# A graph network and a graph attention over 64 graphs: written-out engine programs, with masks, second norm, hW row and softmax sums moved

## The chip, the cores and the metric

The kernel runs on one core of a Trainium2 chip. The metric is device time in microseconds (us) of one execution, taken as the median of several runs. A core has five engines that each work through their own program in order and meet at semaphores: TensorE (PE in the rows; PEld is its weight loading), VectorE (DVE), ScalarE (ACT), GpSimd (POOL) and SyncE (SP), which here only issues DMAs.

## The reference, cut to what matters

There are 64 graphs of 128 nodes with 128 features, an integer matrix `adj` for each, and two layers, each with a norm in front and a residual behind.

```python
def reference(x, adj, ...):
    h = jnp.maximum(_layernorm(x, axis=-1), 0.0)
    x = x + _L0_gnn_ref(h, nodemask, adj, ...)     # relational layer
    h = jnp.maximum(_layernorm(x, axis=-1), 0.0)
    x = x + _L1_gnn_ref(h, adj, ...)               # attention layer
    return x

# relational layer, for each of three directions:
#   h = x @ W.T ; g = h @ Wg.T
#   out += einsum('bnmr,bmrd->bnd', adj == rel, (h + b) * sigmoid(g + bg))
#   then relu(out)
# attention layer:
#   h = x @ W.T + W_b ; q = h @ Q.T + Q_b ; k = h @ K.T + K_b
#   e = q @ k.T / sqrt(128) ; e = where(e >= 0, e, 0.2 * e)
#   e = where(adj == 0, -1e9, e) ; a = softmax(e) ; out = relu(a @ h)
```

The inputs drawn hold only 0 and 1 in `adj`. Then only the third direction, relation 1 with the matrix `adj` transposed, adds anything. Both kernels compute that case and look on the way whether a larger entry occurs; if so a second, general program runs after the first (`on_flag`). It does not run with these inputs.

## The kernel before

Four graphs form a group, side by side in 512 columns; there are 16 groups. Weights are folded once at the start: `w_hg` gives value and gate of the relational layer at once, `w_v` and `v_bias` stand for the product of Q and K, so that the scores are h1T times vT, and `w_hw` gives hW (128 columns) with one more column, the slope term that the leaky ReLU needs.

For a group g the steps are: statistics of x (VectorE, `first_norm_stats`), mean to 1/deviation (GpSimd, `inverse_deviation`, a power of -0.5), the norm itself (VectorE, `first_norm`, L477), four transposes into the bank `b_v` (L603), a ReLU to SBUF (ScalarE), `gates_products` into `b_hg` (a bias product by the tiles `spread` and `parts`, L621, then one product for each graph, L623), tanh (ScalarE), `gated_values` (VectorE, L524), `relational_sum` (L655) against a one-hot mask that GpSimd made from `adj` (`one_hot`, L315), `residual` giving x1 (VectorE, L534). Then the second layer: statistics of x1, 1/deviation, `second_norm` (VectorE, L477 again), transposes into `b_h1`, ReLU, `v_product` into `b_v` (L665), `hw_product` into `b_hg` (a bias product L675, then L677), both moved to SBUF by ScalarE (L390 and L409), `scores_product` into `b_e`, where a product of a diagonal `masker` and GpSimd's mask (L305) adds a huge negative number first (L688, L690). VectorE makes `steep` (L509) and the logits with their maximum (L514) graph by graph; ScalarE takes exponentials with an accumulator as the softmax sum (L427); four transposes into `b_pT`, a copy to SBUF (L417), `weighted_sum` into `b_pv` (L702), a ReLU scaled by the reciprocal of the sums (`attention`, L377), the add of x1 (GpSimd, L324; VectorE for the last group, L567) and the store.

Each engine runs a slot program: `tensor_slot`, `vector_slot`, `scalar_slot`, `pool_slot` list the steps of slot c, each for its own group (c - 3 to c + 2). The function `slots` writes the first and last slots out and runs the middle ones in a hardware loop of four slots (`Fori`). TensorE's order in a slot is `turn_second_norm`(c-1), `turn_p`(c-2), `relational_sum`(c), `v_product`(c-1), `hw_product`(c-1), `scores_product`(c-1), `gates_products`(c+1), `turn_first_norm`(c+2), `weighted_sum`(c-2). Buffers of x, adj, x1 and y are rings of four; most others have two copies, each PSUM bank one. `keep_busy` (L610) is a row of products that nobody reads, before the start, between the folding steps, and in the last two slots. A counting pass of ScalarE (`count_plain`, L399) looks for large entries of `adj`. SyncE issues loads and stores in a fixed order, each behind the waits in front of it.

## Time and profile before

| what | value |
|---|---|
| median of 3 runs | 173.53 us (172.78 to 176.03) |
| the profiled execution | 172.25 us |
| its span, first to last instruction | 170.5 us |
| TensorE busy | 149.2 us, 88% of the span |
| VectorE busy | 137.3 us, 81% |
| ScalarE busy | 113.6 us, 67% |
| GpSimd busy | 109.9 us, 64% |

The profile is that of one execution; times of instructions come from it, so a sum made from them is to be set against 170.5 us of span and 172.25 us of time, not against the median. A busy share is an average over a start, a long regular middle and an end. The length of a matmul in a row reaches over its pipeline, so the pace (start to start) says more than the length.

### The profile page before, as it was taken

The numbers are of one execution on the slowest core, as the hardware profiler recorded it, in microseconds if no ns is written. First come the engines' busy times: TensorE is split into PE (matmuls) and PEld (weight loads), VectorE is DVE, ScalarE is ACT, GpSimd is POOL, SyncE is SP. The second block draws the span as 40 slices with busy tenths as digits, with TensorE's granted clock in tenths as the row PEclk, the third lists the DMA queues.
The fourth block names the chain that finished last, engine by engine and source line by source line (L and its number), as shares of the span: only waits on it lengthen the run. The fifth ranks groups of instructions, "written<-read, shape, count | busy, mean of one in ns | idle before, by whom it ended". The sixth has DMA issues, their size and how long they took to land.

```text
span 170.5 us, 3947 instructions
## 1 busy us (share of the span) xinstructions
PE 149.2 (88%) x973; PEld 122.9 (72%) x988; DVE 137.3 (81%) x639; ACT 113.6 (67%) x339; POOL 109.9 (64%) x122
## 2 busy tenths in 40 slices
PE   6667949799999999999999999999999999968830
PEld 2335837688888887888888787878888889756620
DVE  0687896989898989898989898999999967664520
ACT  3123294757878687777878786878787878658460
POOL 3348686566595959595969687877777748162020
PEclk9999999999999999999999999999999999999995
DMA  3890205040332324041324142424202020103013
GB/s 90 242 281 3 62 25 166 0 124 1 101 90 74 113 64 126 29 141 33 113 67 131 45 123 61 123 62 123 62 0 62 0 62 4 57 18 109 0 37 103
DMA packets 26962, 13.31 MB, mean 78 GB/s; under 512 B 1344, under 2 KB 26944, under 8 KB 26944
## 3 DMA queue, kind: packets, MB, share of 16 engines
q1 hardware_dynamic: 26512, 12.92, 26.2%
q10 hardware_dynamic: 432, 0.20, 0.4%
q8 instruction: 6, 0.10, 0.3%
q14 instruction: 12, 0.10, 0.2%
HBM read 8.91 MB, written 4.19 MB: 77 GB/s over the span
## 4 chain that ended last, share of the span: by engine, by line
PE 40%; DVE 33%; issue 13%; ACT 4%; DMA 3%; POOL 3%; DVEq 1%; ACTq 0%; SPq 0%; POOLq 0%
DVE pool_of_tiles L477 14%; PE b_agg L655 8%; PE b_h L603 6%; DVE bn L467 5%; PE b_e L690 4%; PE b_pT L603 4%; DVE steep L509 4%; PE b_hg L623 4%; PE b_v L665 4%; PE b_hg L677 4%; DVE logits L514 3%; DMA pool_of_tiles<-in_x 3%; DVE mv L472 2%; POOL rstd L334 2%; DVE neg_max L514 2%
## 5 line engine op out<-in xcount | busy, mean ns | idle before, releaser
L477 DVE TENSOR_SCALAR pool_of_tiles<-pool_of_tiles,mv,rstd 128x128 f32<-128x128 f32 x128 | 42.4, 442 | 3.4 <-POOL rstd L334 3.4
L334 POOL TENSOR_TENSOR rstd<-var_eps,minus_half 128x4 f32<-128x4 f32 x32 | 33.5, 1047 | 2.7
L427 ACT ACTIVATE p<-logits,neg_max 128x128 f32<-128x128 f32 x64 | 25.4, 397 | 13.4 <-DVE neg_max L514 13.4
L331 POOL TENSOR_SCALAR var_eps<-mv 128x4 f32<-128x4 f32 x32 | 8.5, 266 | 39.5 <-DVE mv L472 39.5
L623 PE MATMUL b_hg<-w_hg,pool_of_tiles 128*128 128x256 f32 x128 | 32.8, 379 | 0.0
L467 DVE BATCH_NORM_STATS2 bn<-pool_of_tiles 128x6 f32<-128x128 f32 x128 | 27.7, 277 | 5.9 <-DMA pool_of_tiles<-in_x 5.8
L623 PEld LDWEIGHTS b_hg<-w_hg,pool_of_tiles 128*128 128x128 f32 x128 | 24.2, 189 | 4.4
L324 POOL TENSOR_TENSOR pool_of_tiles<-att,pool_of_tiles 128x512 f32<-128x512 f32 x15 | 19.1, 1272 | 10.0 <-ACT att L377 10.0
L509 DVE TENSOR_SCALAR steep<-b_e,hW 128x128 f32<-128x128 f32 x64 | 20.8, 346 | 5.2 <-PE b_e L690 4.7
L305 POOL TENSOR_SCALAR masked<-adj 128x512 bf16<-128x512 int32 x16 | 24.2, 1510 | 0.9 <-PE b_e L690 0.9
L315 POOL TENSOR_SCALAR onehot<-adj 128x512 f32<-128x512 int32 x16 | 23.8, 1489 | 1.3
L677 PEld LDWEIGHTS b_hg<-w_hw,pool_of_tiles 128*128 128x128 f32 x128 | 16.8, 191 | 5.5 <-issue 5.3
L677 PE MATMUL b_hg<-w_hw,pool_of_tiles 128*128 128x129 f32 x128 | 18.6, 274 | 0.0
L665 PE MATMUL b_v<-pool_of_tiles,w_v 128*128 128x512 f32 x32 | 16.6, 600 | 1.6 <-ACT pool_of_tiles L363 1.6
L377 ACT ACTIVATE att<-b_pv,rinv 128x128 f32<-128x128 f32 x60 | 17.0, 373 | 1.2 <-PE b_pv L702 1.2
L514 DVE CUSTOM_DVE_ANT_0 logits<-b_e,steep 128x128 f32<-128x128 f32 x64 | 17.8, 284 | 0.0
L390 ACT ACTIVATE vT<-b_v,v_bias 128x512 f32<-128x512 f32 x16 | 11.0, 686 | 9.9 <-PE b_v L665 9.9
L690 PE MATMUL b_e<-pool_of_tiles,vT 128*128 128x128 f32 x128 | 16.9, 275 | 0.8
L690 PEld LDWEIGHTS b_e<-pool_of_tiles,vT 128*128 128x128 f32 x128 | 16.8, 192 | 0.6
L655 PE MATMUL b_agg<-vals,onehot 128*128 128x128 f32 x128 | 17.1, 277 | 0.0
L702 PE MATMUL b_pv<-hW,pT 128*128 128x128 f32 x120 | 15.9, 275 | 0.1
L655 PEld LDWEIGHTS b_agg<-vals,onehot 128*128 128x128 f32 x128 | 15.5, 192 | 0.3 <-DVE vals L524 0.2
(102 smaller groups left out, 251.9 us busy)
## 6 DMA issues: line engine op xcount, KB each, us to landing
pool_of_tiles<-in_x SPq DMA_DIRECT2D x16, 256.0 KB, 2.9
adj<-in_adj SPq DMA_DIRECT2D x16, 256.0 KB, 3.2
out<-pool_of_tiles SPq DMA_DIRECT2D x15, 256.0 KB, 2.3
out<-pool_of_tiles SPq DMA_DIRECT2D x2, 128.0 KB, 3.3
rows<-in_L_gnn_b_loop ACTq DMA_DIRECT2D x1, 64.0 KB, 3.2
rows<-in_L_gnn_bg_loop ACTq DMA_DIRECT2D x1, 64.0 KB, 4.0
W_loop<-in_L_gnn_W_loop SPq DMA_DIRECT2D x1, 64.0 KB, 3.8
rows<-in_L_gnn_W_b ACTq DMA_DIRECT2D x1, 64.0 KB, 4.7
```

The costliest lines, as they stand in the source:

```text
L305: pool.tensor_scalar(masked[r][:, :], adj[g % RING][:, :], 0.0, None, ALU.is_equal)\
L315: pool.tensor_scalar(onehot[r][:, :], adj[g % RING][:, :], 1.0, None, ALU.is_equal)\
L334: pool.tensor_tensor(rstd[k][:, :], var_eps[k][:, :], minus_half[:, :], ALU.pow)\
L427: ins = nc.scalar.activation(graph(p[r], b), graph(logits[r], b), ACT.Exp, bias=neg_max[r][:, b:b + 1], scale=-1.0, accum_out=p_sum[r][:, ...
L467: ins = nc.vector.bn_stats(bn[k][:, b, :], graph(tile, b))
L477: ins = nc.vector.tensor_scalar(graph(tile_out, b), graph(tile, b), mv[k][:, b, 0:1], rstd[k][:, b:b + 1], ALU.subtract, ALU.mult)
L509: nc.vector.tensor_scalar(graph(steep, b), graph(b_e, b), SLOPE - 1.0, hW[r][:, b, D:D + 1], ALU.mult, ALU.max).then_inc(S["steep"], 1)
L514: nc.vector.tensor_tensor_reduce(graph(logits[r], b - 1), graph(b_e, b - 1), graph(steep, b - 1), -1.0, 3.0e38, ALU.add, ALU.min, neg_max[ ...
L623: ins = nc.tensor.matmul(hg_view[:, b, :], graph(h0T[r], b), w_hg[:, :], start=False, stop=b % 2 == 1)
L655: ins = nc.tensor.matmul(graph(b_agg, b), graph(onehot[r], b), graph(vals[r], b), start=True, stop=True)
L677: ins = nc.tensor.matmul(hg_view[:, b, 0:D + 1], graph(h1T[r], b), w_hw[:, :], start=False, stop=b % 2 == 1)
L690: ins = nc.tensor.matmul(graph(b_e, b), graph(vT[r], b), graph(h1T[r], b), start=False, stop=b == PER - 1)
```

## The change

All engine programs are written out, with no loop and no slot function: each lists its steps for the groups 0 to 15 in one regular order, and start and end have orders of their own. With that:

- the one-hot mask and the score mask are made by ScalarE as squares of `adj` and of `adj` - 1 (right for entries 0 and 1), whose accumulators replace the counting pass;
- the second norm is done by GpSimd, with a negated mean;
- the bias row of hW is no longer a product on TensorE; VectorE adds it in `hw_to_sbuf`, which ScalarE did before;
- hW has a column of ones, so that `weighted` yields the softmax sums too; the exponentials have no accumulator, and the reciprocal is taken from PSUM after `weighted`;
- `steep` is one instruction for four graphs, and the four logits instructions follow it;
- `b_h1` and `b_pT` become one bank, `b_turn`; `b_pv` has two banks; statistics have two copies; x has 6 tiles, x1 has 8, and the result is added into x1 in place;
- the first x tile comes in two halves on two queues; the score weights are loaded on ScalarE's queue; the score weights' transposes and products stand before the first gates on TensorE; only the first nine `keep_busy` products stay.

The diff, cut to its core (the programs of the five engines are long lists; a typical group of each is shown):

```diff
--- before.py
+++ after.py
...
+X_RING = 6
+ADJ_RING = 4
+Y_RING = 8
+
+ONES = D
+STEEP = D + 1
+HW_COLS = D + 2
...
-        b_pT = bank("b_pT")
-        b_h1 = bank("b_h1")
+        b_pv = bank("b_pv", 1024)
+        b_turn = bank("b_turn")
...
-        def mask(pool, S, j, g):
-
-            if has(j, g):
-                r = g % 2
-                wait(pool, S, "scores", lin(j, g, plus=-1))
-                apart(pool, j, passed)
-                pool.tensor_scalar(masked[r][:, :], adj[g % RING][:, :], 0.0, None, ALU.is_equal)\
-                    .then_inc(S["masked"], 1)
...
-        def pool_slot(pool, S, j, c):
-            mask(pool, S, j, c)
-            one_hot(pool, S, j, c + 1)
-            inverse_deviation(pool, S, j, c + 2, 0)
-            inverse_deviation(pool, S, j, c, 1)
-            if not is_last(j, c - 3):
-                add_attention(pool, S, j, c - 3)
...
-                nc.scalar.activation(hW[r][:, :, :], hg_view[:, :, 0:D + 1], ACT.Copy).then_inc(S["hwS"], 1)
...
-                    ins = nc.scalar.activation(graph(p[r], b), graph(logits[r], b), ACT.Exp,
-                                               bias=neg_max[r][:, b:b + 1], scale=-1.0, accum_out=p_sum[r][:, b:b + 1])
...
-        def second_norm(dve, S, j, g):
-            if has(j, g):
-                dve.wait_ge(S["rstd1"], lin(j, g, plus=1))
-                wait(dve, S, "h1_turned", lin(j, g, plus=-1))
-                norm_apply(xn1[g % 2], x1[g % RING], 1).then_inc(S["xn1"], 1)
...
-                for b in range(PER + 1):
-                    if b < PER:
-
-
-                        nc.vector.tensor_scalar(graph(steep, b), graph(b_e, b), SLOPE - 1.0, hW[r][:, b, D:D + 1],
-                                                ALU.mult, ALU.max).then_inc(S["steep"], 1)
-                    if b >= 1:
-                        dve.wait_ge(S["steep"], lin(j, g, PER, b))
-                        apart(dve, j, passed)
-                        nc.vector.tensor_tensor_reduce(graph(logits[r], b - 1), graph(b_e, b - 1), graph(steep, b - 1),
-                                                       -1.0, 3.0e38, ALU.add, ALU.min,
-                                                       neg_max[r][:, b - 1:b]).then_inc(S["logits"], 1)
...
-                        nc.tensor.matmul(hg_view[:, b:b + 2, 0:D + 1], spread[:, :], twice(parts[:, 2 * D:3 * D + 1]),
-                                         start=True, stop=False)
-                    ins = nc.tensor.matmul(hg_view[:, b, 0:D + 1], graph(h1T[r], b), w_hw[:, :], start=False,
-                                           stop=b % 2 == 1)
...
-        def tensor_slot(pe, S, j, c, flagging=False):
...
-            turn_second_norm(pe, S, j, c - 1)
-            turn_p(pe, S, j, c - 2)
-            if ends(j, c, 2):
-                keep_busy(4)
-            relational_sum(pe, S, j, c)
-            v_product(pe, S, j, c - 1)
-            hw_product(pe, S, j, c - 1)
-            scores_product(pe, S, j, c - 1)
-            gates_products(pe, S, j, c + 1)
-            turn_first_norm(pe, S, j, c + 2)
-            weighted_sum(pe, S, j, c - 2)
...
+        def load_first_half(engine, S, half):
+            two_graphs = slice(half * PER // 2, (half + 1) * PER // 2)
+            engine.dma_start(by_graph(x[0])[:, two_graphs, :], x_dram[0][:, two_graphs, :]).then_inc(S["x_half"][half], 16)
+        def sync_program(sp, S, first):
+            if first:
+                load_first_half(sp, S, 1)
+                load_gate_weights(sp)
+            else:
+                load_first_half(sp, S, 0)
+                load_first_half(sp, S, 1)
+            load_x(sp, S, 1)
+            load_adj(sp, S, 0)
+            load_adj(sp, S, 1)
+            if first:
+                load_score_biases(sp)
+            load_x(sp, S, 2)
+            load_adj(sp, S, 2)
+            load_x(sp, S, 3)
...
+            store(sp, S, 2)
+            load_x(sp, S, 11)
+            load_adj(sp, S, 10)
+            store(sp, S, 3)
+            load_x(sp, S, 12)
+            load_adj(sp, S, 11)
+            store(sp, S, 4)
...
+        def second_deviation(pool, S, g):
+            r = g % 2
+            pool.wait_ge(S["stats1"], g + 1)
+            wait(pool, S["xn1"], g - 1)
+            pool.tensor_scalar(neg_mean[r][:, :], mv[1][r][:, :, 0], -1.0, 0.0, ALU.mult, ALU.add)
+            pool.tensor_scalar(var_eps[1][r][:, :], mv[1][r][:, :, 1], EPS, 1.0, ALU.add, ALU.mult).then_inc(S["var_eps1"], 1)
+            pool.wait_ge(S["var_eps1"], g + 1)
+            pool.tensor_tensor(rstd[1][r][:, :], var_eps[1][r][:, :], minus_half[:, :], ALU.pow).then_inc(S["rstd1"], 1)
+
+        def second_norm(pool, S, g):
+            r = g % 2
+            pool.wait_ge(S["rstd1"], g + 1)
+            wait(pool, S["h1_turned"], g - 1)
+            for b in range(PER):
+                ins = pool.tensor_scalar(graph(xn1[r], b), graph(x1[g % Y_RING], b), neg_mean[r][:, b:b + 1],
+                                         rstd[1][r][:, b:b + 1], ALU.add, ALU.mult)
+            ins.then_inc(S["xn1"], 1)
+
+        def add_attention(pool, S, g):
+            r = g % Y_RING
+            pool.wait_ge(S["att"], g + 1)
+            pool.tensor_tensor(x1[r][:, :], att[g % 2][:, :], x1[r][:, :], ALU.add).then_inc(S["y"], 1)
...
+            first_deviation(pool, S, 12)
+            add_attention(pool, S, 4)
+            second_deviation(pool, S, 7)
+            second_norm(pool, S, 7)
...
+        def relu_second(act, S, g):
+            act.wait_ge(S["h1_turned"], g + 1)
+            wait(act, S["scores"], g - 1)
+            wait(act, S["hw"], g - 1)
+            nc.scalar.activation(h1T[g % 2][:, :], b_turn[:, :], ACT.Relu).then_inc(S["h1T"], 1)
...
+        def one_hot(act, S, g, exact):
+
+            act.wait_ge(S["adj_in"][g % ADJ_RING], 16 * (g // ADJ_RING + 1))
+            wait(act, S["agg"], g - 1)
...
+                nc.scalar.activation(onehot[g % 2][:, :], adj[g % ADJ_RING][:, :], ACT.Square,
+                                     accum_out=squares[:, 0, g:g + 1]).then_inc(S["onehot"], 1)
+
+        def mask(act, S, g, exact):
+
+            act.wait_ge(S["adj_in"][g % ADJ_RING], 16 * (g // ADJ_RING + 1))
+            wait(act, S["scores"], g - 1)
...
+        def pT_to_sbuf(act, S, g):
+            act.wait_ge(S["p_turned"], g + 1)
+            wait(act, S["pv"], g - 1)
+            nc.scalar.activation(pT[g % 2][:, :], b_turn[:, :], ACT.Copy).then_inc(S["pT"], 1)
...
+                ins = nc.scalar.activation(graph(p[r], b), graph(logits[r], b), ACT.Exp, bias=neg_max[r][:, b:b + 1],
+                                           scale=-1.0)
+            ins.then_inc(S["p"], 1)
...
+        def scalar_program(act, S, first):
+            one_hot(act, S, 0, exact=not first)
+            one_hot(act, S, 1, exact=not first)
+            if first:
+                fold_queries_keys(act)
+            relu_first(act, S, 0)
+            mask(act, S, 0, exact=not first)
+            if first:
+                fold_scores(act)
+            mask(act, S, 1, exact=not first)
+            gate_tanh(act, S, 0)
+            relu_first(act, S, 1)
+            one_hot(act, S, 2, exact=not first)
+            gate_tanh(act, S, 1)
+            relu_first(act, S, 2)
+            relu_first(act, S, 3)
+            one_hot(act, S, 3, exact=not first)
+            gate_tanh(act, S, 2)
+            relu_second(act, S, 0)
+            v_to_sbuf(act, S, 0)
...
+            v_to_sbuf(act, S, 15)
+            pT_to_sbuf(act, S, 14)
+            exponentials(act, S, 15)
+            attention(act, S, 14)
+            pT_to_sbuf(act, S, 15)
+            attention(act, S, 15)
...
+        def first_norm(dve, S, g):
+            r = g % 2
+            dve.wait_ge(S["rstd0"], g + 1)
+            wait(dve, S["h0_turned"], g - 1)
+            for b in range(PER):
+                ins = nc.vector.tensor_scalar(graph(xn0[r], b), graph(x[g % X_RING], b), mv[0][r][:, b, 0:1],
+                                              rstd[0][r][:, b:b + 1], ALU.subtract, ALU.mult)
+            ins.then_inc(S["xn0"], 1)
...
+        def hw_to_sbuf(dve, S, g):
+            dve.wait_ge(S["hw"], g + 1)
+            wait(dve, S["pv"], g - 1)
+            nc.vector.tensor_tensor(hW[g % 2][:, :, :], hg_view[:, :, 0:HW_COLS],
+                                    hw_row[:, :].unsqueeze(1).to_broadcast([128, PER, HW_COLS]), ALU.add)\
+                .then_inc(S["hwS"], 1)
+
+        def scores_to_logits(dve, S, g):
+
+            r = g % 2
+            dve.wait_ge(S["hwS"], g + 1)
+            dve.wait_ge(S["scores"], g + 1)
+            nc.vector.scalar_tensor_tensor(by_graph(steep), by_graph(b_e), SLOPE - 1.0,
+                                           hW[r][:, :, STEEP:STEEP + 1].to_broadcast([128, PER, D]), ALU.mult, ALU.max)\
+                .then_inc(S["steep"], 1)
+            wait(dve, S["p"], g - 1)
+            dve.wait_ge(S["steep"], g + 1)
+            for b in range(PER):
+                nc.vector.tensor_tensor_reduce(graph(logits[r], b), graph(b_e, b), graph(steep, b), -1.0, 3.0e38,
+                                               ALU.add, ALU.min, neg_max[r][:, b:b + 1]).then_inc(S["logits"], 1)
+
+        def invert_sums(dve, S, g):
+            dve.wait_ge(S["pv"], g + 1)
+            wait(dve, S["att"], g - 1)
+            nc.vector.reciprocal(rinv[g % 2][:, :], pv_view[:, :, ONES]).then_inc(S["rinv"], 1)
...
+        def vector_program(dve, S, first, more=None):
+            first_statistics(dve, S, 0)
+            if first:
+                fold_gate_rows(dve)
+            if first:
+                fold_turned(dve)
+            first_norm(dve, S, 0)
+            first_statistics(dve, S, 1)
+            first_statistics(dve, S, 2)
+            first_norm(dve, S, 1)
+            first_statistics(dve, S, 3)
+            gated_values(dve, S, 0)
+            first_norm(dve, S, 2)
+            residual(dve, S, 0, more)
+            second_statistics(dve, S, 0)
+            first_norm(dve, S, 3)
+            gated_values(dve, S, 1)
...
+            residual(dve, S, 6, more)
+            second_statistics(dve, S, 6)
+            first_norm(dve, S, 10)
+            gated_values(dve, S, 7)
+            first_statistics(dve, S, 12)
+            hw_to_sbuf(dve, S, 5)
+            invert_sums(dve, S, 4)
+            scores_to_logits(dve, S, 5)
...
+        def turn_first(pe, S, g, after):
+            pe.wait_ge(S["xn0"], g + 1)
+            wait(pe, S["h0T"], g)
+            wait(pe, S["vT"], after)
+            turn(b_v, xn0[g % 2]).then_inc(S["h0_turned"], 1)
+
+        def turn_second(pe, S, g, after):
+            pe.wait_ge(S["xn1"], g + 1)
+            wait(pe, S["h1T"], g)
+            wait(pe, S["pT"], after)
+            turn(b_turn, xn1[g % 2]).then_inc(S["h1_turned"], 1)
+
+        def turn_p(pe, S, g, after):
+            pe.wait_ge(S["p"], g + 1)
+            wait(pe, S["pT"], g)
+            wait(pe, S["h1T"], after)
+            turn(b_turn, p[g % 2]).then_inc(S["p_turned"], 1)
+
+        def gates(pe, S, g, after):
+            pe.wait_ge(S["h0T"], g + 1)
+            wait(pe, S["vals"], g)
+            wait(pe, S["hwS"], after)
...
+        def v_product(pe, S, g, after):
+            pe.wait_ge(S["h1T"], g + 1)
+            wait(pe, S["vT"], g)
+            wait(pe, S["h0T"], after)
+            nc.tensor.matmul(b_v[:, :], w_v[:, :], h1T[g % 2][:, :], start=True, stop=True).then_inc(S["v"], 1)
+
+        def hw_product(pe, S, g, after):
+            pe.wait_ge(S["h1T"], g + 1)
+            wait(pe, S["hwS"], g)
+            wait(pe, S["vals"], after)
+            for b in range(PER):
+                ins = nc.tensor.matmul(hg_view[:, b, 0:HW_COLS], graph(h1T[g % 2], b), w_hw[:, :], start=True, stop=True)
+            ins.then_inc(S["hw"], 1)
...
+        def weighted(pe, S, g):
+            pe.wait_ge(S["pT"], g + 1)
+            pe.wait_ge(S["hwS"], g + 1)
+            wait(pe, S["att"], g)
+            for b in range(PER):
+                ins = nc.tensor.matmul(pv_view[:, b, 0:D + 1], graph(pT[g % 2], b), hW[g % 2][:, b, 0:D + 1], start=True,
+                                       stop=True)
+            ins.then_inc(S["pv"], 1)
...
+        def tensor_program(pe, S, first):
+            if first:
+                turn_score_weights(pe)
+            if first:
+                query_key_products(pe)
+            turn_first(pe, S, 0, after=0)
+            if first:
+                score_products(pe)
+            if first:
+                pe.wait_ge(gates_folded, 2)
+                pe.wait_ge(folded, 5)
+            gates(pe, S, 0, after=0)
...
+            turn_second(pe, S, 5, after=4)
+            gates(pe, S, 7, after=5)
+            turn_first(pe, S, 8, after=5)
+            turn_p(pe, S, 4, after=6)
+            v_product(pe, S, 5, after=9)
+            hw_product(pe, S, 5, after=8)
+            weighted(pe, S, 4)
+            scores(pe, S, 5)
+            relational(pe, S, 7)
+            turn_second(pe, S, 6, after=5)
...
+            hw_product(pe, S, 14, after=16)
+            weighted(pe, S, 13)
+            scores(pe, S, 14)
+            turn_second(pe, S, 15, after=14)
+            v_product(pe, S, 15, after=16)
+            hw_product(pe, S, 15, after=16)
+            turn_p(pe, S, 14, after=16)
+            if first:
+                turn_flag(pe, S)
+            scores(pe, S, 15)
+            weighted(pe, S, 14)
+            turn_p(pe, S, 15, after=16)
+            weighted(pe, S, 15)
```

## Rows read from the trace of the kernel before

**Rows 1.** Page, its head and part 1: busy time, share of span, instructions.

```profile
span 170.5 us, 3947 instructions
...
PE 149.2 (88%) x973; PEld 122.9 (72%) x988; DVE 137.3 (81%) x639; ACT 113.6 (67%) x339; POOL 109.9 (64%) x122
```

**Rows 2.** Timeline, 29 to 43 us: start, length, engine, line, operation, count.

```profile
29.21 0.61 DVE L509 TENSOR_SCALAR steep<-b_e,hW 128x128 f32<-128x128 f32 x2 [1.26 <-PE b_e L690]
```

**Rows 3.** Timeline, 140 us to the end.

```profile
142.36 0.61 DVE L509 TENSOR_SCALAR steep<-b_e,hW 128x128 f32<-128x128 f32 x2 [1.17 <-PE b_e L690]
...
148.29 0.87 DVE L467 BATCH_NORM_STATS2 bn<-pool_of_tiles 128x6 f32<-128x128 f32 x4
...
149.20 0.38 DVE L472 BATCH_NORM_AGGREGATE mv<-bn 128x2 f32<-128x6 f32 x4
...
150.98 1.27 POOL L324 TENSOR_TENSOR pool_of_tiles<-att,pool_of_tiles 128x512 f32<-128x512 f32 x1
151.04 2.06 DVE L477 TENSOR_SCALAR pool_of_tiles<-pool_of_tiles,mv,rstd 128x128 f32<-128x128 f32 x4 [1.46 <-POOL rstd L334]
...
158.42 0.61 DVE L509 TENSOR_SCALAR steep<-b_e,hW 128x128 f32<-128x128 f32 x2 [2.23 <-PE b_e L690]
...
159.12 1.46 PE L610 MATMUL b_h<-spread 128*128 128x512 bf16 x6
```

**Rows 4.** Chain that ended last, 112 us to the end: start, length, what.

```profile
120.78 0.44 PE b_pT L603 x4
121.22 0.89 PE b_agg L655 x8
122.11 0.86 PE b_v L665 x2
122.98 0.11 PE b_hg L675
123.09 0.45 PE b_hg L677 x4
...
124.14 1.05 PE b_e L690 x8
125.20 0.22 PE b_hg L621
125.41 0.86 PE b_hg L623 x4
...
153.16 0.67 PE b_h L603 x4
```

**Rows 5.** Groups by line, shapes apart: busy, mean ns, idle before.

```profile
L334 POOL TENSOR_TENSOR rstd<-var_eps,minus_half 128x4 f32<-128x4 f32 x32 | 33.5, 1047 | 2.7
...
L514 DVE CUSTOM_DVE_ANT_0 logits<-b_e,steep 128x128 f32<-128x128 f32 x64 | 17.8, 284 | 0.0
...
L427 ACT ACTIVATION_READ_ACCUMULATOR p<-logits,neg_max 128x1 f32 x64 | 12.0, 187 | 0.0
L399 ACT ACTIVATE counted_out<-adj,minus_half 128x512 bf16<-128x512 int32 x16 | 11.4, 713 | 0.1
L534 DVE SCALAR_TENSOR_TENSOR pool_of_tiles<-b_agg,pool_of_tiles 128x512 f32<-128x512 f32 x16 | 11.1, 691 | 5.1 <-PE b_agg L655 4.8
...
L524 DVE SCALAR_TENSOR_TENSOR vals<-th,b_hg 128x512 f32<-128x512 f32 x16 | 10.8, 674 | 0.1
...
L409 ACT ACTIVATE hW<-b_hg 128x516 f32<-128x516 f32 x16 | 9.4, 589 | 0.7 <-PE b_hg L677 0.7
...
L331 POOL TENSOR_SCALAR var_eps<-mv 128x4 f32<-128x4 f32 x32 | 8.5, 266 | 39.5 <-DVE mv L472 39.5
```

**Rows 6.** Timeline, 90 to 110 us.

```profile
98.11 1.09 DVE L477 TENSOR_SCALAR pool_of_tiles<-pool_of_tiles,mv,rstd 128x128 f32<-128x128 f32 x4
```

**Rows 7.** Timeline, 0 to 34 us.

```profile
1.31 4.02 PE L610 MATMUL b_h<-spread 128*128 128x512 bf16 x9 [1.31 <-POOL minus_half L924]
...
12.30 0.38 PE L621 MATMUL b_hg<-parts,spread 128*128 128x512 bf16 x1 [0.45 <-ACT pool_of_tiles L355]
```

1301 lines of the change are left out of this document (760 added, 541 removed).

## The prediction

> **What bounds the kernel now.** I read the page first. The busy line [rows 1] puts TensorE at 88% and VectorE at 81% of the span, with ScalarE and GpSimd near two thirds, so the two fuller engines are where a stage can be tight. The profiled span is 170.5 us and that execution took 172.25 us, so 1.75 us lie around the span.
>
> The next view is the timeline, for the pace. VectorE begins the logits (first `steep`, L509) of group 0 at 29.21 us [rows 2] and of group 13 at 142.36 us [rows 3]: 13 slots in 113.15 us, 8.70 us a slot. Before them lie 29.2 us of start, after them 28.1 us of tail, split by the logits of group 15 at 158.42 us [rows 3] into 16.1 and 12.1 us.
>
> Third, the chain that ended last gives TensorE's price of each step [rows 4]: four transposes 0.44 us, the relational sum 0.89 (the weighted sum, also eight weight loads, I price alike), the v product 0.86, an hW bias product 0.11 and two graphs' hW products 0.45, scores 1.05, gates 0.22 + 0.86 for two graphs. One slot: 3 x 0.44 + 2 x 0.89 + 0.86 + 2 x (0.11 + 0.45) + 1.05 + 2 x 1.08 = 8.29 us of the 8.70. So TensorE is the bound in the middle with some 0.4 us of waiting; start and tail, 57 us together, are chains of latency.
>
> **The change, part by part.**
>
> *hW bias off TensorE.* Two 0.11 us products leave each slot: 0.22 us, TensorE's own need falls to 8.07 us. VectorE adds the row while it evicts hW. The trace has no such instruction; the nearest, a 512-column VectorE pass over PSUM plus an SBUF operand, is 0.69 us (L534) [rows 5]. ScalarE loses its eviction of 0.59 us (L409) [rows 5].
>
> *Masks to ScalarE.* Two integer Squares with an accumulator per group, priced by the counting pass they replace, 0.71 us each (L399) [rows 5]. ScalarE gains 0.71, loses 0.59 and the sums' accumulator reads, 4 x 0.19 us [rows 5]: no heavier than now, with a third of its time free. On GpSimd the two mask passes go.
>
> *Ones column.* The softmax sums come out of the weighted sum (129 columns for 128: nothing I can price). The reciprocal moves behind the weighted sum. In mid-kernel it runs on VectorE before the logits, where VectorE waits for scores; in the tail it adds some 0.3 us.
>
> *`steep` for four graphs at once.* Four passes of about 0.3 us (two in 0.61 us [rows 3]) become one of 0.69 us. The four logits passes, 0.28 us each [rows 5], follow it: logits of a group 0.69 + 1.1 = 1.8 us, as long as now, but the first exponential starts later.
>
> *Second norm to GpSimd.* VectorE loses four L477 passes (1.09 us undisturbed [rows 6]). GpSimd gains four 128-column passes that no row shows. From below, one costs the 0.27 us of a 4-column one (L331) [rows 5]; from above, a quarter of the work of the two-input 512-column add, 1.27 us [rows 3], over that floor: 0.27 + 0.25 = 0.52. I take 0.5, so 2.0 us for the group, behind 0.27 + 0.27 + 1.05 us of mean, variance and power [rows 5]. GpSimd's sum per group: 1.3 + 1.6 + 2.0 + 1.3 = 6.2 us, no bound. In mid-kernel x1's statistics end about 3 us into a slot and TensorE wants the norm at its end, so up to about 1.05 us a pass stays hidden.
>
> *The order.* This decides, since most buffers are now single or double and each engine goes strictly in order. I name steps by the new functions, groups by number, in TensorE's slot 5: `turn_second`(5), `gates`(7), `turn_first`(8), `turn_p`(4), `v_product`(5), `hw_product`(5), `weighted`(4), `scores`(5), `relational`(7). VectorE goes logits(4), `residual`(6), `second_statistics`(6), `first_norm`(10), `gated_values`(7), `first_statistics`(12), `hw_to_sbuf`(5), `invert_sums`(4). Here `first_norm`(10) overwrites the buffer of group 8 and waits for `turn_first`(8) of the same slot; `gated_values`(7) is queued behind it; `hw_product`(5) overwrites the bank of gates(7) and waits for `gated_values`(7). That closes a ring: first norm 1.09 [rows 6], gated values 0.67 [rows 5], then on TensorE hW 0.90, weighted 0.89, scores 1.05, relational 0.89, `turn_second` 0.44, gates 2.16, `turn_first` until its reader starts 0.67 (as the transposes of 153.16 us) [rows 4], handovers 0.1: 8.86 us. Of the 0.22 us taken from TensorE nothing arrives while this ring turns. `first_norm` stands so from `first_norm`(9) to `first_norm`(15): 7 slots, 62.0 us. In the other six there is a smaller stall: `v_product` shares its bank with `turn_first` and waits for the ReLU between (0.59 as L409, 0.2 of latency, less 0.44 of `turn_p`), about 0.4, so 8.07 + 0.4 = 8.5; the first has no wait for a full pipe (I get 7.75 by following it) and the last no `turn_first` (8.0). Six: 7.75 + 4 x 8.5 + 8.0 = 49.75. Thirteen slots: 111.8 us, against 113.15.
>
> The ring leaves first norm no room beside GpSimd. Undisturbed, four take 1.09 us; next to a GpSimd add they took 2.06 us [rows 3], and the second goes on only when the add ends. In my order first norm runs at about 3.2 to 4.3 us of the slot and GpSimd's second norm at 4.6 to 6.6, with the small power operation between: apart, but by 0.3 us. The Trainium skill (Advanced Engine Details and Errata, Mode Summary) says that VectorE instructions which use two SBUF ports and GpSimd instructions block each other; the 2.06 us agree. By that rule the second norm on GpSimd, if it slides under first norm, gives back what it saved.
>
> *Start.* Gates(0) began at 12.30 us [rows 7]. Loads are reissued (x of group 0 in halves on two queues, score weights on ScalarE's queue), and the weight products for scores now stand ahead of it on TensorE; the fillers `keep_busy`(3) and (2) go. TensorE's work from gates(0) to the end of scores(0) in the new order: three gates, three relational sums, five transposes, v, hW, scores = 6.5 + 2.7 + 2.2 + 0.9 + 0.9 + 1.05 = 14.2 us. Stalls by following the queues: `gated_values`(0) behind `first_statistics`(3), 1.7; `turn_first`(3) behind `first_norm`(3), 0.9; v behind tanh and ReLU, 0.9: 3.5. That ends at 30.0 us, or 1.0 later if all weight products stand in front; I take 30.2. It is no gain: group 0 arrives 1 us later with more of groups 1 to 3 done, which the fill slots already use.
>
> *Tail.* From logits(13) to logits(15): logits 1.8, residual 0.69 [rows 5], statistics 0.9 + 0.4 [rows 3], mean, variance and power 1.6, second norm 2.0, transposes 0.67, ReLU 0.6, v 0.86 and its latency 0.1, hW 0.9, `turn_p` 0.44, scores 1.05 + 0.2, handovers 0.4: 12.6 us against 16.1. Statistics now follow at once, and first norm's queue and the 2.06 us pass are gone. From there to the end 12.1 us, as now: the single `steep` saves 0.6, the late reciprocal and `attention`(14) ahead of the last `pT_to_sbuf` cost as much.
>
> Sum: 30.2 + 111.8 + 12.6 + 12.1 = 166.7 us of span, 168.45 with the 1.75 us around it, against 172.25: 0.978. The runs' median, 173.53, lies 0.7% above the profiled execution; at the same ratio 169.7 us.
>
> **Rivals.**
>
> *Slow start of TensorE.* The nine filler products at 1.31 us took 0.45 us each, those at 159.12 us 0.24 [rows 7, 3]. Without the later fillers the first gates may still run at the slow pace: 2.16 us doubled and about as much again in the weight products that are not hidden, less what they wait anyway: +2.2 us, 171.9. The Trainium skill (TensorE: Matmul & The Clock Gate, What's actually happening) says that 1.2 GHz is the default and 2.4 GHz is granted after busy time; this agrees with the two paces. Against it: the weight products themselves keep TensorE working. 0.20.
>
> *First norm meets GpSimd* (the other side). If the second norm slides under first norm, the ring grows by up to 2.06 - 1.09 = 0.97 us in 7 slots: +6.8 us, 176.5, 1.7% slower. It decides from 0.55 us a slot (3.85 us in all); a slot more of it in the fill takes it past 2%. For it: 0.3 us of room. Against: after a delay the two move together, since both hang on the same statistics. 0.18.
>
> *TensorE stays the bound.* If my ring has slack that I don't see, 13 slots cost 13 x 8.07 = 104.9: span 159.8, 162.8 as a median. Against: each wait of the ring stands in the code. 0.12.
>
> *The forecast*, 0.45, its own range 167 to 172. The remaining 0.05 are longer disturbances of the written-out order (a load that comes late behind a store in SyncE's queue).
>
> **How the numbers follow.** A difference under about 2% can hardly be told from none for this kernel; 2% lie at 170.1 us. Of the forecast's 0.45 I put 0.27 below that and 0.18 above; the slow start is nearly all "same" (0.18); TensorE as bound is 0.12 faster; of the meeting with GpSimd 0.05 are same and 0.13 slower; the rest, 0.07, is slower. Faster 0.39, same 0.41, slower 0.20. The range holds most of both neighbours, 163.5 to 176.0 us.
>
> **What the profile after would show.** Right: a slot of 8.8 to 8.9 us in the middle, VectorE's first norm waiting for the transposes of `turn_first`, TensorE's hW product waiting for `vals`; logits(0) near 30 us; 12 to 13 us from logits(13) to (15). Wrong: first norm at 1.5 us or more (GpSimd); gates(0) at 4 us (slow start); slots near 8.1 with no wait ahead of hW (no ring); `turn_second` waiting for GpSimd's norm (its passes over 1 us).

## The result, and the profile after

The changed kernel takes 174.19 us (median of 20 runs, 173.41 to 177.43), the kernel before 173.30 us beside it (20 runs). The ratio is 1.0097 with a 95% interval of 1.0065 to 1.0129: 1% slower, where 2% faster was forecast. Here and below a ratio is taken from the fast runs of each kernel alone, so it is not exactly the ratio of the medians. The profiled execution has a span of 171.7 us against 170.5.

The page's head and busy line, which answer [rows 1]:

```profile
span 171.7 us, 3443 instructions
...
PE 148.5 (86%) x941; PEld 121.8 (71%) x941; DVE 119.5 (70%) x544; ACT 106.8 (62%) x285; POOL 93.2 (54%) x175
```

VectorE lost 18 us of work, GpSimd 17 and ScalarE 7; the span grew. The view to read is the one of [rows 2, 3]: VectorE's timeline, the begin of the logits (`steep`, now L725) of groups 0, 3, 10, 13 and 15.

```profile
34.56 0.69 DVE L725 SCALAR_TENSOR_TENSOR steep<-b_e,hW 128x512 f32<-128x512 f32 x1
...
59.90 0.69 DVE L725 SCALAR_TENSOR_TENSOR steep<-b_e,hW 128x512 f32<-128x512 f32 x1 [0.92 <-PE b_e L991]
...
123.08 0.69 DVE L725 SCALAR_TENSOR_TENSOR steep<-b_e,hW 128x512 f32<-128x512 f32 x1 [0.99 <-PE b_e L991]
...
148.81 0.69 DVE L725 SCALAR_TENSOR_TENSOR steep<-b_e,hW 128x512 f32<-128x512 f32 x1 [0.99 <-PE b_e L991]
...
161.22 0.69 DVE L725 SCALAR_TENSOR_TENSOR steep<-b_e,hW 128x512 f32<-128x512 f32 x1 [0.84 <-PE b_e L991]
```

| term of the sum, us | before | forecast | after |
|---|---|---|---|
| logits(0) begin | 29.21 | 30.2 | 34.56 |
| 13 slots, logits(0) to (13) | 113.15 | 111.8 | 114.25 |
| of these, the 7 slots of the ring (3 to 10) | | 62.0 | 63.18 |
| the other six | | 49.75 | 51.07 |
| logits(13) to (15) | 16.06 | 12.6 | 12.41 |
| to the end of the span | 12.08 | 12.1 | 10.48 |
| span | 170.5 | 166.7 | 171.7 |

The tail gave what was forecast and more, 5.25 us. The start took 5.35 us back and the slots 1.1.

The start, in the timeline of 0 to 36 us:

```profile
9.61 0.47 PE L1013 MATMUL b_pv<-ident,W_wb 128*128 128x128 f32 x1 [1.21 <-DMA K_w<-in_L_gnn_K_w]
...
15.09 0.59 PE L959 MATMUL b_hg<-parts,spread 128*128 128x512 bf16 x1
...
15.47 1.91 PE L960 MATMUL b_hg<-w_hg,pool_of_tiles 128*128 128x256 f32 x4
17.17 0.63 PE L959 MATMUL b_hg<-parts,spread 128*128 128x512 bf16 x1
...
19.31 1.03 PE L927 MATMUL b_v<-ident,pool_of_tiles 128*128 128x128 f32 x4
...
21.98 0.38 PE L959 MATMUL b_hg<-parts,spread 128*128 128x512 bf16 x1
...
22.20 1.03 PE L960 MATMUL b_hg<-w_hg,pool_of_tiles 128*128 128x256 f32 x4
23.06 0.38 PE L959 MATMUL b_hg<-parts,spread 128*128 128x512 bf16 x1
```

The same instructions (gates, L959 and L960) run at half pace at 15 us and at full pace at 22 us: from the start of L960 to the next row it is 1.70 us at 15.47 and 0.86 us at 22.20. Gates(0) begin at 15.09 us against 12.30 [rows 7] and take until T1(1), the transposes of group 1, at 19.31: 4.2 us for 2.16 us of work. Ahead of them everything hangs on K_w, a score weight that lands at 9.6 us.

One slot, in the timeline of 85 to 98 us:

```profile
90.91 1.11 DVE L683 TENSOR_SCALAR pool_of_tiles<-pool_of_tiles,mv,rstd 128x128 f32<-128x128 f32 x4 [0.24 <-PE b_v L927]
...
91.69 1.10 PE L975 MATMUL b_v<-pool_of_tiles,w_v 128*128 128x512 f32 x2 [0.45 <-ACT pool_of_tiles L414]
91.94 0.68 DVE L690 SCALAR_TENSOR_TENSOR vals<-th,b_hg 128x512 f32<-128x512 f32 x1
...
92.77 1.13 PE L982 MATMUL b_hg<-w_hw,pool_of_tiles 128*128 128x130 f32 x8
...
93.73 1.06 PE L1000 MATMUL b_pv<-hW,pT 128*128 128x129 f32 x8
```

First norm (L683) waits for the transposes, as forecast. But at the hW product (L982) two things end together: gated values at 92.62 us and the v product at 92.79. The v product in turn waits for ScalarE's ReLU (L414). So there are two rings (closed chains of waits, in which the last step of a slot releases the first step of the next) within 0.2 us of each other, and the page doesn't say which one binds. That was the first question for the experiments; the second was the start.

The norm that moved, in the groups by line (mean in ns behind the busy time), and then in the timeline of 29.5 to 42 us, where it ran beside first norm:

```profile
L335 POOL TENSOR_SCALAR pool_of_tiles<-pool_of_tiles,neg_mean,rstd 128x128 f32<-128x128 f32 x64 | 28.9, 464 | 1.7
...
L683 DVE TENSOR_SCALAR pool_of_tiles<-pool_of_tiles,mv,rstd 128x128 f32<-128x128 f32 x64 | 17.7, 342 | 1.9 <-PE b_v L927 1.7 <-POOL rstd L319 0.2
```

```profile
30.80 1.11 DVE L683 TENSOR_SCALAR pool_of_tiles<-pool_of_tiles,mv,rstd 128x128 f32<-128x128 f32 x4
30.88 2.04 POOL L335 TENSOR_SCALAR pool_of_tiles<-pool_of_tiles,neg_mean,rstd 128x128 f32<-128x128 f32 x4
```

### The profile page after: what moved, and what is told of

Its sections match the earlier page's. It is cut to its first block, busy times and chain, and to the rows that moved or that the text cites. A ratio compares the mean times of both kernels' runs of the same rounds, so it can differ in the third digit from the quotient of the medians.

```text
span 171.7 us, 3443 instructions
## 1 busy us (share of the span) xinstructions
PE 148.5 (86%) x941; PEld 121.8 (71%) x941; DVE 119.5 (70%) x544; ACT 106.8 (62%) x285; POOL 93.2 (54%) x175
## 4 chain that ended last, share of the span: by engine, by line
PE 55%; ACT 23%; DVE 7%; issue 7%; DMA 4%; ACTq 2%; DVEq 0%
PE b_v L975 9%; PE b_hg L982 9%; PE b_e L991 8%; PE b_pv L1000 8%; ACT p L475 8%; PE b_hg L960 7%; ACT pool_of_tiles L414 5%; DVE steep L725 4%; DMA K_w<-in_L_gnn_K_w 4%; PE b_agg L968 3%; ACT pool_of_tiles L420 3%; ACT th L482 3%; ACT onehot L449 2%; PE b_turn L927 2%; PE b_e L989 2%
## 5 line engine op out<-in xcount | busy, mean ns | idle before, releaser
L960 PE MATMUL b_hg<-w_hg,pool_of_tiles 128*128 128x256 f32 x128 | 34.6, 395 | 0.0
L335 POOL TENSOR_SCALAR pool_of_tiles<-pool_of_tiles,neg_mean,rstd 128x128 f32<-128x128 f32 x64 | 28.9, 464 | 1.7
L960 PEld LDWEIGHTS b_hg<-w_hg,pool_of_tiles 128*128 128x128 f32 x128 | 25.4, 199 | 5.1 <-issue 0.3
L475 ACT ACTIVATE p<-logits,neg_max 128x128 f32<-128x128 f32 x64 | 20.4, 391 | 5.7 <-DVE neg_max L731 5.7
L982 PEld LDWEIGHTS b_hg<-w_hw,pool_of_tiles 128*128 128x128 f32 x128 | 16.1, 190 | 9.8 <-issue 9.8
L325 POOL TENSOR_SCALAR neg_mean<-mv 128x4 f32<-128x4 f32 x16 | 3.1, 193 | 33.8 <-DVE mv L669 33.8
L725 DVE SCALAR_TENSOR_TENSOR steep<-b_e,hW 128x512 f32<-128x512 f32 x16 | 11.1, 692 | 13.0 <-PE b_e L991 12.7
L683 DVE TENSOR_SCALAR pool_of_tiles<-pool_of_tiles,mv,rstd 128x128 f32<-128x128 f32 x64 | 17.7, 342 | 1.9 <-PE b_v L927 1.7
L716 DVE TENSOR_TENSOR hW<-b_hg,hw_row 128x520 f32<-128x520 f32 x16 | 11.0, 689 | 10.6 <-PE b_hg L982 10.5
L1000 PE MATMUL b_pv<-hW,pT 128*128 128x129 f32 x128 | 17.0, 275 | 0.8 <-ACT pT L468 0.8
L982 PE MATMUL b_hg<-w_hw,pool_of_tiles 128*128 128x130 f32 x128 | 17.5, 280 | 0.2 <-DVE vals L690 0.2
L1000 PEld LDWEIGHTS b_pv<-hW,pT 128*128 128x128 f32 x128 | 15.6, 191 | 1.6 <-ACT pT L468 1.3
```

The costliest lines, as they stand in the source:

```text
L335: ins = pool.tensor_scalar(graph(xn1[r], b), graph(x1[g % Y_RING], b), neg_mean[r][:, b:b + 1], rstd[1][r][:, b:b + 1], ALU.add, ALU.mult)
L475: ins = nc.scalar.activation(graph(p[r], b), graph(logits[r], b), ACT.Exp, bias=neg_max[r][:, b:b + 1], scale=-1.0)
L725: nc.vector.scalar_tensor_tensor(by_graph(steep), by_graph(b_e), SLOPE - 1.0, hW[r][:, :, STEEP:STEEP + 1].to_broadcast([128, PER, D]), AL ...
L960: ins = nc.tensor.matmul(hg_view[:, b, :], graph(h0T[g % 2], b), w_hg[:, :], start=False, stop=b % 2 == 1)
L982: ins = nc.tensor.matmul(hg_view[:, b, 0:HW_COLS], graph(h1T[g % 2], b), w_hw[:, :], start=True, stop=True)
L1000: ins = nc.tensor.matmul(pv_view[:, b, 0:D + 1], graph(pT[g % 2], b), hW[g % 2][:, b, 0:D + 1], start=True, stop=True)
```

## The experiments

All are edits of the changed kernel; ratios are to the kernel before. "Ring slots" is the mean of the seven slots 3 to 10. The terms come from one profiled execution each. Slots with the same order repeat within 0.02 us from kernel to kernel; the start does not: in the seven kernels with the start of the change (after, e3, e4, e5, e7, e8, e9) logits(0) begin between 33.83 and 35.41 us. The kernel before was measured again beside each batch, with medians of 173.42 us for e1 to e4, 173.36 for e5 to e8, 173.10 for e9 and e10, 172.16 for e11 and e12 and 173.31 for e13, so small differences of ratios between batches mean little.

| run | logits(0) | ring slots | other six | 13 to 15 | end | ratio (95%) |
|---|---|---|---|---|---|---|
| after | 34.56 | 9.03 | 51.07 | 12.41 | 10.48 | 1.0097 (1.0065 to 1.0129) |
| e1 fillers | 31.40 | 9.02 | 51.08 | 12.42 | 11.43 | 0.9941 (0.9886 to 0.9995) |
| e2 gates first | 35.87 | 9.02 | 51.08 | 12.41 | 11.67 | 1.0142 (1.0082 to 1.0202) |
| e3 one_hot late | 35.41 | 9.02 | 50.94 | 12.41 | 10.67 | 1.0101 (1.0030 to 1.0171) |
| e4 values first | 34.36 | 8.81 | 51.07 | 12.42 | 10.47 | 0.9973 (0.9904 to 1.0042) |
| e5 = e3 + e4 | 34.50 | 8.74 | 50.95 | 12.41 | 12.04 | 1.0028 (0.9970 to 1.0086) |
| e6 = e5 + e1 + tail | 31.47 | 8.74 | 50.95 | 12.41 | 10.57 | 0.9810 (0.9752 to 0.9869) |
| e7 bias back | 34.74 | 9.17 | 52.31 | 12.86 | 10.61 | one run |
| e8 norm back | 33.83 | 9.02 | 51.06 | 12.41 | 11.13 | one run |
| e9 turn ahead | 34.66 | 8.78 | 49.72 | 12.42 | 10.46 | 0.9965 (0.9908 to 1.0023) |
| e10 all | 30.72 | 8.82 | 49.71 | 12.41 | 10.59 | 0.9772 (0.9680 to 0.9865) |
| e11 stats late | 31.25 | 8.72 | 49.81 | 12.42 | 10.50 | 0.9675 (0.9635 to 0.9716) |
| e12 start | 30.50 | 8.72 | 49.83 | 12.41 | 10.64 | 0.9697 (0.9641 to 0.9753) |
| e13 values | 31.19 | 8.54 | 49.81 | 14.09 | 10.32 | 0.9521 (0.9467 to 0.9576) |

### The start: e1 and e2

```diff
 transposes of W and Wg
+keep_busy(3)
 product of W and Wg
+keep_busy(2)
 turn_score_weights(pe)
+keep_busy(2)
 query_key_products(pe)
+keep_busy(1)
 turn_first(pe, S, 0, after=0)
+keep_busy(2)
```

> Ten more filler products of TensorE are put into its gaps of the start: 3 behind the weight transposes, 2 behind the W*Wg product, 2 behind the three score-weight transposes, 1 behind the query-key products, 2 behind turn_first(0). Pace theory (the start is late because TensorE works at half pace until about 20 us, after gaps): gates(0) takes about 2.2 us instead of 4.2, its T1(1) about 0.55 instead of 1.03, logits(0) come some 2 us earlier than 34.56, the ratio to the changed kernel is about 0.987. Rival (the late landing of K_w and the order of the work set the start, the pace is only seen there): gates(0) still begins at about 15 us, logits(0) stay within 0.5 us of 34.56 and the time does not change.

The timeline of e1, 0 to 36 us:

```profile
13.81 0.38 PE L959 MATMUL b_hg<-parts,spread 128*128 128x512 bf16 x1
...
14.02 1.02 PE L960 MATMUL b_hg<-w_hg,pool_of_tiles 128*128 128x256 f32 x4
```

The pace theory holds: gates(0) run at full pace from the first row, and logits(0) come 3.16 us earlier, more than the 2 us expected, because the products ahead of the gates gain too: gates(0) begin 1.28 us earlier and take 2.15 us, where they took 4.22. K_w lands at the same 9.6 us, so the rival falls. The ratio is 0.985 of the changed kernel's.

e2 puts gates(0) back in front of the score weights, with the norm and ReLU of group 0 in front on their engines:

```diff
-turn_score_weights; query_key_products; turn_first(0); score_products; gates(0); turn_first(1)
+turn_first(0); gates(0); turn_score_weights; turn_first(1); query_key_products
 relational(0); gates(1)
+score_products
-fold_gate_rows; fold_turned; first_norm(0); first_statistics(1)       (VectorE)
+first_norm(0); fold_gate_rows; first_statistics(1); fold_turned
```

> The order of the start is put back as it was in the kernel before: gates(0) ahead of the score weights on TensorE, first_norm(0) ahead of fold_gate_rows and fold_turned behind it on VectorE, relu_first(0) and tanh(0) ahead of fold_queries_keys on ScalarE; nothing else changes. Order theory: gates(0) begins at 10 to 12 us instead of 15.1, logits(0) come at 30 to 31.5 instead of 34.56, the time falls by 3 to 4 us. Pace rival (half pace follows wherever the gaps lie): gates(0) is earlier but still 4 us long, logits(0) gain 1 to 2 us. Third possibility: logits(0) need the scores' weights, now later, and nothing is gained.

The timeline of e2, 0 to 36 us:

```profile
10.00 1.91 PE L960 MATMUL b_hg<-w_hg,pool_of_tiles 128*128 128x256 f32 x4
...
16.59 1.11 PE L927 MATMUL b_v<-ident,pool_of_tiles 128*128 128x128 f32 x4 [2.97 <-DVE pool_of_tiles L683]
```

Gates(0) begin at 9.62 us, but at half pace, and then TensorE stands for 2.97 us: first norm of group 1 is queued behind `fold_turned`, which now waits for the later transposes. Logits(0) come at 35.87 us. So this isn't the order of before in its effect, and it doesn't price the order. An earlier gates(0) alone brought nothing here; how much of that is the late first norm and how much the pace, the run doesn't separate.

### Which ring binds: e3, e4, e5

e3 shortens ScalarE's ring, e4 VectorE's, e5 both.

```diff
-one_hot(act, S, 8); gate_tanh(act, S, 7); relu_first(act, S, 8); pT_to_sbuf(act, S, 4)       (e3, g = 7 to 15)
+gate_tanh(act, S, 7); relu_first(act, S, 8); pT_to_sbuf(act, S, 4); one_hot(act, S, 8)
-first_norm(dve, S, 10); gated_values(dve, S, 7)       (e4, g = 9 to 15)
+gated_values(dve, S, 7); first_norm(dve, S, 10)
```

> In ScalarE's slots 7 to 15 one_hot(g) (0.45 us) moves from ahead of tanh(g-1) to behind pT_to_sbuf(g-4), where ScalarE waits for v; nothing else changes. Theory of ScalarE's ring (scores, steep, logits, exponentials, relu_second, one_hot, tanh, relu_first, v, hW, weighted, scores; 9.03 us): the ring loses 0.45 us and the next one, VectorE's by way of first norm and gated values, binds at about 8.88; seven to eight slots give 1.0 to 1.3 us. If no other ring were near: 0.45 a slot, 3.2 to 3.6 us. Theory of the prediction (VectorE's ring through first norm and gated values binds): slots stay 9.03 and the time does not change.

The timeline of e3, 85.5 to 96.5 us:

```profile
91.75 1.11 DVE L683 TENSOR_SCALAR pool_of_tiles<-pool_of_tiles,mv,rstd 128x128 f32<-128x128 f32 x4 [0.24 <-PE b_v L927]
...
92.78 0.68 DVE L690 SCALAR_TENSOR_TENSOR vals<-th,b_hg 128x512 f32<-128x512 f32 x1
...
93.61 1.13 PE L982 MATMUL b_hg<-w_hw,pool_of_tiles 128*128 128x130 f32 x8
```

Against its `steep` (87.82 us) hW starts at 5.79 us, as in the changed kernel (92.77 - 86.98). The slot stays at 9.02. The edit shortened ScalarE's ring less than expected: v starts 4.65 us behind `steep` instead of 4.71, since tanh now waits 0.43 us for the gates. So e3 alone says little about my reading after the result, that ScalarE's ring binds; e4 settles it.

> On VectorE gated_values(g-3) moves ahead of first_norm(g) for g from 9 to 15; nothing else changes. Theory of ScalarE's ring: gated values come 1.1 us earlier, but the hW product still waits behind v and v for ScalarE, so the slots from 9 on stay at 9.0 (within 0.1), unless first norm, which now lies later, is itself lengthened by the second norm on GpSimd: then first norm takes 1.5 us or more instead of 1.1 and T1 comes later. Theory of the prediction (first norm and gated values in one queue bind): slots fall to about 8.0 to 8.5 and 3 us or more are gained.

The timeline of e4, 85.5 to 96.5 us:

```profile
90.27 0.69 DVE L690 SCALAR_TENSOR_TENSOR vals<-th,b_hg 128x512 f32<-128x512 f32 x1 [0.43 <-ACT th L482]
...
90.86 1.10 PE L975 MATMUL b_v<-pool_of_tiles,w_v 128*128 128x512 f32 x2 [0.46 <-ACT pool_of_tiles L414]
90.88 1.11 DVE L683 TENSOR_SCALAR pool_of_tiles<-pool_of_tiles,mv,rstd 128x128 f32<-128x128 f32 x4
91.62 1.91 POOL L335 TENSOR_SCALAR pool_of_tiles<-pool_of_tiles,neg_mean,rstd 128x128 f32<-128x128 f32 x4
...
91.80 1.06 PE L982 MATMUL b_hg<-w_hw,pool_of_tiles 128*128 128x130 f32 x8
```

The slot falls to 8.81: the ring of the prediction was the one that bound. It doesn't fall to 8.0, because v still waits 0.46 us for ScalarE's ReLU, and hW now follows v at once. First norm keeps its 1.11 us although GpSimd's second norm starts 0.37 us before it ends; GpSimd's four passes grow from 1.75 to 1.91 us.

> Both edits of the slots at once: one_hot(g) behind pT_to_sbuf(g-4) on ScalarE for g from 7, and gated_values(g-3) ahead of first_norm(g) on VectorE for g from 9. Theory of two rings (VectorE's through first norm and gated values at 9.03 us binds in the changed kernel, ScalarE's through one_hot, tanh and relu_first at 8.81 us is the next, as the run with the gated values first left it): the slot loses up to 0.45 us more and comes to 8.35 to 8.5 us. Rival (what held the slot at 8.81 when the gated values went first was not ScalarE's order): it stays at 8.8.

With both, 8.74, not 8.4. ScalarE's order costs only 0.07 more, which e3 shows as well in the two slots after the ring (8.74 for 8.81). What is left is the smaller stall of the prediction: v shares its bank with `turn_first` and waits 0.39 us for the ReLU between. In the timeline of e5, 93 to 104 us:

```profile
98.47 0.60 PE L927 MATMUL b_turn<-ident,p 128*128 128x128 f32 x4
99.46 1.10 PE L975 MATMUL b_v<-pool_of_tiles,w_v 128*128 128x512 f32 x2 [0.39 <-ACT pool_of_tiles L414]
100.39 1.06 PE L982 MATMUL b_hg<-w_hw,pool_of_tiles 128*128 128x130 f32 x8
```

The 0.39 us count from the end of a row, and a row's length reaches over the pipeline. Start to start, `turn_p` to v takes 0.99 us, where four transposes without a wait take 0.44 [rows 4]: the stall costs 0.55 us, and v to hW 0.93 for 0.86 another 0.07. Without both, TensorE's own work of a slot is 8.12 us: three sets of transposes at 0.44, gates 2.16, scores 1.11, v 0.86, and the relational sum, hW and `weighted` at 0.89 each.

The ratio of e5 hides the gain: its end took 12.04 us in the profiled execution, 0.94 of the 1.56 us more because `weighted`(15) ran at half pace, the rest behind the issue of the last store. Half pace also came in e1. The first row below is that of e1, timeline of 146 to 175 us, the second that of e5, 155 to 175 us, the third that of the changed kernel, 146 to 175 us.

```profile
162.14 2.03 PE L1000 MATMUL b_pv<-hW,pT 128*128 128x129 f32 x8 [0.85 <-ACT pT L468]
```

```profile
163.13 2.09 PE L1000 MATMUL b_pv<-hW,pT 128*128 128x129 f32 x8 [0.85 <-ACT pT L468]
```

```profile
165.28 1.16 PE L1000 MATMUL b_pv<-hW,pT 128*128 128x129 f32 x8 [0.85 <-ACT pT L468]
```

### Joined: e6

```diff
+fillers of e1, orders of e5, and in the tail:
 weighted(pe, S, 14)
+pe.wait_ge(S["pT"], 15)
+keep_busy(6)
 turn_p(pe, S, 15, after=16)
+keep_busy(3, b_v)
 weighted(pe, S, 15)
```

> Both edits of the slots, the ten fillers at the start, and in the tail six fillers ahead of turn_p(15) and three ahead of weighted(15) (with the fillers at the start alone weighted(15) took 2.03 us where the changed kernel has 1.16). If the three places add up: logits(0) at 31.4, seven to eight slots at 8.35 to 8.5 instead of 9.03, weighted(15) 1.1 us and the end 10.5 us behind logits(15): span 164 to 165.5, a ratio to the kernel before of 0.955 to 0.97. Rival (the parts don't add, since a shorter slot is given back in the tail or TensorE falls to half pace in another place): 0.98 to 0.995.

Each part gives in the joined kernel what it gave alone. The ratio misses the expected 0.955 to 0.97 because the slot is 8.74 and not 8.4 (7 to 9 slots of 0.3 us). Its six runs lie within 0.6 us (168.38 to 168.98), nine of the ten of e5 within 2.0 (171.20 to 173.19).

### Two parts of the change undone: e7 and e8

```diff
 for b in range(PER):       (hw_product, e7: dead work, overwritten by the next product)
+    if b % 2 == 0:
+        nc.tensor.matmul(hg_view[:, b:b + 2, 0:HW_COLS], spread[:, :], twice(parts[:, 0:HW_COLS]), start=True, stop=True)
     ins = nc.tensor.matmul(hg_view[:, b, 0:HW_COLS], ...)
-second_norm(pool, S, g)       (e8, g = 4 to 14)
+second_norm_here(dve, S, g)       (VectorE, between invert_sums(g-2) and scores_to_logits(g-1))
```

> The two products that put the bias row into the hW bank stand again ahead of the products of hw_product, as dead work that the next product overwrites (about 0.22 us of TensorE a group); nothing else changes. Theory that TensorE's hW step lies in the ring that binds: the slot grows from 9.03 to about 9.25 us. Rival (as the prediction said, nothing of these 0.22 us arrives while the ring turns; they lie in a wait): the slot stays at 9.03.

The timeline of e7, 85 to 97 us:

```profile
94.03 0.27 PE L983 MATMUL b_hg<-parts,spread 128*128 128x260 bf16 x1
94.14 0.61 PE L985 MATMUL b_hg<-w_hw,pool_of_tiles 128*128 128x130 f32 x4
```

13 slots take 116.49 us for 114.25: 0.14 more in each slot of the ring, 0.21 in the others. Taking the bias off TensorE was worth 2.2 us of the slots, and in the ring as well, since hW is a step of it: from the first product of that step to `weighted` it is 1.11 us instead of 0.96.

> The second norm of groups 4 to 14 goes back from GpSimd to VectorE, behind invert_sums, where VectorE waits 0.99 us for the scores; nothing else changes. Theory (in this order VectorE's busy time is not what binds, the ring through first norm is, and it doesn't hold the second norm): VectorE's four passes take 1.1 us, steep starts at most 0.15 us later in its slot and the slot stays at 9.03 within 0.15. Rival (the move to GpSimd is what keeps VectorE's queue short): the slot grows by 0.5 to 1.1 us.

The timeline of e8, 85 to 97 us (its first norm of x1 on VectorE is L707, `steep` L723):

```profile
94.19 1.10 DVE L707 TENSOR_SCALAR pool_of_tiles<-pool_of_tiles,mv,rstd 128x128 f32<-128x128 f32 x4
...
95.26 0.69 DVE L723 SCALAR_TENSOR_TENSOR steep<-b_e,hW 128x512 f32<-128x512 f32 x1
```

Four passes of VectorE, 1.10 us, fit where it waited 0.99 us for the scores, and the slot stays at 9.02 us. In the regular slots of this order moving the second norm to GpSimd brought nothing. Its worth in the tail, where the norm is in the chain, wasn't tried.

### Out of the ring: e9 to e13

The two stalls (first norm's and v's) were now both put down to `turn_first` standing behind the 2.16 us of gates.

```diff
-gates(pe, S, 7); turn_first(pe, S, 8)       (e9, from turn_first(4); with e3)
+turn_first(pe, S, 8); gates(pe, S, 7)
-gate_tanh(act, S, 7); relu_first(act, S, 8)
+relu_first(act, S, 8); gate_tanh(act, S, 7)
```

> turn_first(g) moves ahead of gates(g-1) on TensorE for g from 4, relu_first(g) ahead of tanh(g-1) on ScalarE, and one_hot(g) behind pT_to_sbuf(g-4) for g from 7; VectorE's order stays that of the changed kernel (first_norm ahead of gated_values). Theory (first_norm(10) waits for turn_first(8), and v_product waits for the ReLU behind turn_first; both waits follow from turn_first standing behind the 2.16 us of gates): both go, the slot falls from 9.03 to TensorE's own work, 8.74 less the 0.39 of idle time ahead of v in the run with both rings, that is 8.35 us; logits(0) to (13) take 114.25 - 7 x 0.68 - 5 x 0.39 = 107.5. Rival (8.74 is set by something else than this wait, such as gated values that come late for the hW product behind ScalarE's later tanh): 8.7 to 9.0.

The timeline of e9, 84 to 95 us:

```profile
92.47 0.87 DVE L665 BATCH_NORM_STATS2 bn<-pool_of_tiles 128x6 f32<-128x128 f32 x4 [1.28 <-DMA pool_of_tiles<-in_x]
...
93.67 0.67 DVE L716 TENSOR_TENSOR hW<-b_hg,hw_row 128x520 f32<-128x520 f32 x1
...
94.25 0.17 DVE L737 RECIPROCAL rinv<-b_pv 128x4 f32<-128x4 f32 x1
```

Neither first norm nor v waits any more, as the theory said. Yet 13 slots take 111.16 us, not 107.5, and the slot settles at 8.67. Statistics of a later x wait 1.28 us for their load, and behind them in VectorE's queue stand the eviction of hW and the reciprocal on which ScalarE's next steps hang.

> The same order of the slots, with the fillers at the start and in the tail as in the run that joined them, and at the start first_norm(0) ahead of fold_turned on VectorE, so that it doesn't wait for K_w. If the parts add up: logits(0) at 30.9 to 31.4 instead of 31.47, 13 slots of 107.5, 12.4 to logits(15) and 10.6 to the end: span 162 to 162.5, a ratio to the kernel before of 0.94 to 0.955. If shorter slots are given back elsewhere (later loads, GpSimd's chain of norms and adds as the next bound at 8.7): 0.965 to 0.98.

```diff
+orders of e9, fillers of e6, and at the start:       (e10)
-fold_turned(dve); first_norm(dve, S, 0)
+first_norm(dve, S, 0); fold_turned(dve)
-first_statistics(dve, S, 12); hw_to_sbuf(dve, S, 5); invert_sums(dve, S, 4)       (e11: e10 and this)
+hw_to_sbuf(dve, S, 5); invert_sums(dve, S, 4); first_statistics(dve, S, 12)
-query_key_products(pe); turn_first(pe, S, 0); score_products(pe); gates(pe, S, 0)       (e12: e11 and this)
+turn_first(pe, S, 0); query_key_products(pe); gates(pe, S, 0); score_products(pe)       (two fillers go)
+gated_values(g-3) ahead of first_norm(g), as in e4       (e13: e12 and this)
```

e10 stops at a ratio of 0.977, the second case of its expectation. The slots settle at 8.67 again, with the same wait for the load; 13 slots take 111.48 us.

> As the run with all orders joined (logits(0) at 30.72, slots settling at 8.68), and on VectorE first_statistics(g) for g from 10 stands behind invert_sums(g-8) instead of ahead of hw_to_sbuf(g-7). Theory (with the shorter slot first_statistics waits for its load, 1.28 us in the slot read, which holds up hw_to_sbuf and the inverse of the sums behind it, and so ScalarE's attention, masks and exponentials): the slots fall to TensorE's own 8.35, the ratio to the kernel before is 0.94 to 0.96. Rival (ScalarE's own order or GpSimd sets 8.68): slots stay at 8.67, ratio 0.975 as before.

> As the run before it, and at the start turn_first(0) and gates(0) stand ahead of the score products on TensorE (with relu_first(0) ahead of fold_queries_keys and tanh(0) ahead of fold_scores on ScalarE). Theory (with TensorE at its full pace, what is left of the late start is the order: gates(0) wait behind the products that hang on K_w, which lands at 9.5 us): gates(0) begin at 11.7 instead of 13.35, logits(0) come 0.8 to 1.5 us earlier than 30.72. Rival (what comes ahead of logits(0) is TensorE's own work, the same in either order): less than 0.4 us.

> As the run before it, and gated_values(g-3) stands ahead of first_norm(g) on VectorE for g from 9. In that run the hW product waited 0.39 us a slot for vals, which stood behind 1.08 us of first norm. Theory (the ring of the prediction had only changed its way in: not the transposes but the tanh now end late, and first norm ahead of gated values still costs 0.39 us): 7 slots fall from 8.74 to 8.35 us, TensorE's own work, span 164.4 - 7 x 0.39 = 161.7, a ratio of 0.945 to 0.96. Rival (another engine's order sets 8.7): slots stay, ratio 0.97.

The timeline of e11, 72 to 92 us, and that of e13, 75 to 92 us, at the hW product:

```profile
87.46 1.13 PE L982 MATMUL b_hg<-w_hw,pool_of_tiles 128*128 128x130 f32 x8 [0.39 <-DVE vals L690]
```

```profile
85.43 1.02 PE L975 MATMUL b_v<-pool_of_tiles,w_v 128*128 128x512 f32 x2
...
86.66 1.13 PE L982 MATMUL b_hg<-w_hw,pool_of_tiles 128*128 128x130 f32 x8 [0.20 <-DVE vals L690]
```

e11 takes the load's wait out, but the slot is no shorter, 8.74, so that wait was not all that held it: hW waits 0.39 us for gated values, which stand behind first norm. e13 changes that one order and the slot falls to 8.56. It is not TensorE's own work that is left: start to start, v to hW still takes 1.23 us for 0.86, because gated values now wait 0.71 us for tanh. The 8.35 us of the expectations came from taking the 0.39 us of a row off 8.74; start to start it is the 8.12 us above, and 0.44 us a slot remain in e13.

At the start the expected 0.8 to 1.5 us did not come. e10 and e11 have one start and e12 and e13 another: gates(0) begin at 13.35 and 13.89 us in the first two, at 12.14 and 12.94 in the others, logits(0) at 30.72 and 31.25, and at 30.50 and 31.19. On the mean that is 1.1 us for gates(0) and 0.14 for logits(0), less than the 0.5 to 0.7 between two executions of the same start. The rival (less than 0.4 us) holds.

e13 has the lowest median, 165.54 us. Its ratio falls into the expected range although the slot gained only half of what was expected, since the kernel before took 173.31 us beside it and 172.16 beside e12: against e12's median of 166.62 us the gain is 0.6%, not the 1.8% between the ratios. In its profiled execution v and hW of group 14 ran at half pace in the tail (14.09 for 12.41).

## Why the prediction was wrong

**Start, 30.2 for 34.56: the step that failed.** The sum priced TensorE at full pace [rows 4] in a stretch whose rows of before already showed two paces, and I kept the slow start as a rival at 0.20. It happened: gates(0) took 4.22 us for 2.16, and e1 gets 3.16 us back by fillers alone, where I had priced 2.2; from that price I had taken off what the weight products wait anyway, but gates(0) also begin 1.28 us later. With full pace, 31.40 is left, 1.2 us later than forecast. What follows gates(0) was summed rightly, 17.7 us for 17.59 in e1; their begin was not. They begin at 13.81 us in e1, behind all weight products and K_w's landing, for 12.30 [rows 7]; I had named 1.0 us for that and taken 0.2 of it. The Trainium skill (TensorE: Matmul & The Clock Gate, What's actually happening) gives 1.2 GHz as the default and 2.4 GHz after sustained work. The paces agree, 1.70 and 0.86 us for the same four products; removing fillers was speaking against the change, and I gave it too little.

**Ring, 8.86 for 9.03: right mechanism, term too small.** e4 shows that first norm and gated values in one queue bind, and e3 fits it. Start to start, the steps measure (after): first norm to hW 1.86 us, as priced with its handover; hW to weighted 0.96 for 0.90; scores 1.11 for 1.05; `turn_first` until its reader 0.71 for 0.67. I had priced the steps by rows of before and added nothing where a step starts out of a wait: 0.17 us a slot, 1.2 us in all.

**The other six, 49.75 for 51.07: the v stall was too small.** TensorE's own work was right, 8.12 us start to start for 8.07. The stall was priced at 0.4 us (ReLU 0.59 and 0.2 of latency, less `turn_p`); it costs 0.62 in e5, where the ReLU starts 0.26 us behind `turn_p`, v 0.15 us behind the ReLU, and hW 0.07 us late behind v. ScalarE's order adds 0.06. So 8.5 became 8.74 to 8.81.

**"Of the 0.22 us nothing arrives while this ring turns": wrong.** hW is in the ring; e7 shows 0.14 of it there, 0.21 elsewhere.

**Second norm on GpSimd.** Priced at 0.5 us a pass, it measures 0.464. Its saving on VectorE, which the sum put at nothing in the slots, is nothing (e8).

**First norm meets GpSimd (0.18): where they met, it cost nearly nothing.** In the changed kernel's slots they stay apart. In its fill the first norm at 30.80 us runs beside GpSimd's norm and keeps 1.11 us; GpSimd's four take 2.04 us for 1.75. The longest first norm of any of these kernels is 1.31 us, in e1, e2 and e3, beside three such passes. So the rival's 0.97 us, read from a two-input add [rows 3], was not the price of this instruction.

**TensorE stays the bound (0.12): no.** Nor is it in e13, whose 8.56 is 0.44 us above TensorE's own work.

**Tail.** 12.6 for 12.41: right in sum. The sum followed the norm, and GpSimd's norm of group 15 ends at 156.00 us; `turn_second`(15) begins at 156.15, straight behind scores(14), through which the chain that ended last runs. Two paths of the same length meet there, of which I had seen one. The end, 12.1 for 10.48: the steps up to the issue of the last store take 6.58 us, much as before (6.82), but the store and what follows take 3.9 against 5.3 us. Why is open, and that the whole sum misses by no more than 5.0 us is to that extent luck.

**Sum.** 4.4 us of start, 1.2 of ring and 1.3 of the other slots, less 1.8 in the tail, make the 5.0 us between 166.7 and 171.7. The sign was lost in the start: without its 4.4 us the span is 167.3.

## What to carry to other kernels

In a written-out order, follow for each wait both the buffer's reader and what else is queued behind the waiting instruction: here one swap of two instructions (gated values ahead of first norm, e4) took 0.22 us off a slot, and moving a whole norm from one engine to another changed nothing in the slots (e8). When products that nobody reads are taken out of a start or an end full of gaps, price the work behind them at TensorE's slow pace, and keep them where TensorE waits. After each stall that is removed, look for the next within a few tenths of a microsecond: between 9.03 and 8.56 us the slot was held in turn by first norm, by ScalarE's order, by v's wait for its bank and by gated values. Count what TensorE needs from start to start, not from the idle time behind a row's end.

## What the runs showed of the hardware

The half pace is the lower level of TensorE's clock, but the profile doesn't always say so. The view by stretches of the changed kernel and then that of e5, whose start is the same, 12 to 16 us (granted clock third from the end):

```profile
12.00:16.00 4.00, 4.00 (x18) 3.40 (x18) 3.69 (x22) 2.78 (x12) 2.08 (x4) 1.00 0.69 177
```

```profile
12.00:16.00 4.00, 4.00 (x18) 3.40 (x17) 3.69 (x22) 2.84 (x12) 2.14 (x4) 0.50 0.67 173
```

Gates(0) took the same 0.59 and 1.91 us in both. In e5 the row reads 0.50, the level of 1.2 GHz; in the changed kernel it reads 1.00 in every stretch of the first 35 us, while gates ran at half pace until about 20 us. There the pace tells the level, not that row. In the last steps the same `weighted`(15) behind the same 0.85 us of idle time took 1.16 us in one kernel and 2.03 and 2.09 in e1 and e5, where the row reads 0.53 and 0.50; with fillers ahead of it, in e6 and e13, it took 1.16.

GpSimd and VectorE: a two-input add beside a norm of VectorE took it from 1.09 to 2.06 us [rows 3], but a second norm on GpSimd, one input and two values for each row, left it at 1.11 us, beside nearly all of it (30.80 us of the changed kernel) or its last third (e4); GpSimd's four passes grew from 1.75 to 2.04 and 1.91 us. In the kernel before, GpSimd's mask from integers, also of one input, lies in between, first norm taking 1.49 us beside it (timeline of 90 to 110 us):

```profile
92.32 1.52 POOL L305 TENSOR_SCALAR masked<-adj 128x512 bf16<-128x512 int32 x1
92.50 1.49 DVE L477 TENSOR_SCALAR pool_of_tiles<-pool_of_tiles,mv,rstd 128x128 f32<-128x128 f32 x4
```

The Trainium skill (Advanced Engine Details and Errata, Mode Summary) says that two-port VectorE instructions and GpSimd block each other. The row of before agrees; the rows with the second norm don't for VectorE, and the measurement decides. What GpSimd computes beside it matters; why, no run here shows.
